# FFN down product with tokens on partitions: scale on GpSimd, activation on ScalarE in the expert steps, no gate transposes

**Trace summary.** How to read it: one execution, slowest core, us unless ns; L and a number is a source line. 1 busy time by engine, 2 the same in 40 slices (tenths; PEclk the granted TensorE clock), 3 DMA queues, 4 the chain that set the end, 5 groups by cost and what they waited for, 6 DMA issues and landing times.

```text
span 1131.3 us, 18730 instructions
## 1 busy us (share of the span) xinstructions
PE 1037.8 (92%) x6530; PEld 626.4 (55%) x6530; DVE 850.2 (75%) x2176; ACT 583.5 (52%) x902; POOL 366.8 (32%) x691
## 2 busy tenths in 40 slices
PE   2788999999989999899998999999999999999997
PEld 2654343278865334348885434336887543433886
DVE  5778888467878888727887888845788788883687
ACT  5744565734363665673345465564435356557342
POOL 5343312234343321222543342213344333122342
PEclk9999999999999999999999999999999999999999
DMA  8290000000158000000128300000013900000002
GB/s 216 68 122 10 2 1 2 20 20 19 62 90 83 2 2 2 2 20 19 38 76 105 37 1 3 1 21 19 1 61 80 113 2 2 1 2 20 20 20 76
DMA packets 49777, 41.32 MB, mean 37 GB/s; under 512 B 9680, under 2 KB 49168, under 8 KB 49680
## 3 DMA queue, kind: packets, MB, share of 16 engines
q1 hardware_dynamic: 49680, 40.08, 19.5%
HBM read 19.74 MB, written 4.19 MB: 21 GB/s over the span
## 4 chain that ended last, share of the span: by engine, by line
PE 66%; DVE 18%; issue 7%; ACT 5%; POOL 3%; SPq 0%; DMA 0%; DVEq 0%; ACTq 0%; POOLq 0%
PE ps_main L1318 20%; PE ps_acc L1318 9%; PE ps_acc L1593 9%; PE ps_spare L1392 9%; PE ps_main L1567 6%; PE ps_spare L1318 6%; DVE mxa L1096 5%; DVE ps_spare L1093 4%; ACT pexp L933 3%; DVE sgf L1139 2%; PE ps_spare L1414 1%; PE ps_spare L1396 1%; POOL hd_lo L752 1%; PE ps_spare L1327 1%; DVE rb L1060 1%
## 5 line engine op out<-in xcount | busy, mean ns | idle before, releaser
L933 ACT ACTIVATE pexp<-ps_main 128x1024 f32<-128x1024 f32 (+3 forms) x384 | 293.2, 809 | 173.0 <-PE ps_main L1567 170.7
L1392 PE MATMUL ps_spare<-ks,qs 96*128 96x512 bf16 (+3 forms) x768 | 228.4, 331 | 31.5 <-DVE mxa L1096 11.7
L1096 DVE TENSOR_REDUCE mxa<-ps_spare 128x1 f32<-128x512 f32 (+2 forms) x304 | 199.7, 686 | 47.8 <-PE ps_spare L1392 27.3
L765 POOL TENSOR_SCALAR_AFFINE_SELECT pexp<-pexp 128x256 f32<-128x256 f32 x256 | 102.2, 407 | 355.8 <-ACT pexp L933 353.6
L1392 PEld LDWEIGHTS ps_spare<-ks,qs 96*128 96x128 bf16 x768 | 71.7, 97 | 218.7 <-DVE mxa L1096 79.8
L1567 PE MATMUL ps_main<-qs,ks 99*128 99x512 bf16 (+3 forms) x768 | 175.4, 327 | 5.0 <-ACT pexp L933 4.6
L1093 DVE CUSTOM_DVE_ANT_0 ps_spare<-ps_spare,causal 128x384 f32<-128x384 f32 (+1 forms) x256 | 157.4, 639 | 19.8 <-PE ps_spare L1392 17.0
L1593 PE MATMUL ps_acc<-pexp,vt 128*32 128x512 f32 (+3 forms) x1536 | 163.9, 498 | 2.6 <-POOL pexp L765 2.4
L773 POOL TENSOR_TENSOR gu_lo<-sgm,gu_hi 128x512 fp32r<-128x512 f32 x64 | 82.8, 1293 | 168.8 <-ACT gu_hi L952 124.7
L952 ACT ACTIVATE gu_hi<-sgm 128x512 fp32r<-128x512 f32 x64 | 40.5, 633 | 125.4 <-DVE sgm L1294 125.4
L1567 PEld LDWEIGHTS ps_main<-qs,ks 99*128 99x128 bf16 x768 | 65.6, 98 | 69.9 <-ACT pexp L933 33.7
(11 more groups left out here) (217 smaller groups left out, 2219.8 us busy)
## 6 DMA issues: line engine op xcount, KB each, us to landing
xr<-in_L_attn_x_dram SPq DMA_DIRECT2D x100, 128.0 KB, 2.2
qs<-qkT SPq DMA_DIRECT2D x96, 128.0 KB, 7.6
out_dram<-x SPq DMA_DIRECT2D x16, 256.0 KB, 2.3
ks<-qkT SPq DMA_DIRECT2D x48, 64.0 KB, 6.0
stage_w<-in_L_attn_w_dram SPq DMA_DIRECT2D x4, 512.0 KB, 5.1
stage_w<-in_L_attn_w_dram SPq DMA_DIRECT2D x1, 1024.0 KB, 6.0
stage_w<-in_L_ffn_gate_w_dram SPq DMA_DIRECT2D x1, 704.0 KB, 6.9
stage_w<-in_L_ffn_up_w_dram SPq DMA_DIRECT2D x1, 704.0 KB, 8.5
```

The lines of the kernel that those rows point to most:

```text
L765: nc.gpsimd.affine_select(out=v, in_=v, compare_op=ALU.is_ge, fill=0.0, base=0, pattern=[[0, 2], [1, P]], channel_multiplier=-1)\
L933: nc.scalar.activation(pexp[:, n % 4, :, 0:w], ps_main[:, 2 * pr:2 * pr + 2, 0:w], ACT.Exp, scale=SCALE).then_inc(exp_done.sem, 1)
L1096: last = nc.vector.reduce_max(dst, ps_spare[:, bank_of(s), 0:nj * kn].rearrange("p (j n) -> p j n", j=nj), AX_X)
L1392: ins = nc.tensor.matmul(o, qs[0:SROWS, c, g * GH + j, (qt - c * CT) * P:(qt - c * CT + 1) * P], ks[0:SROWS, g, k0:k0 + kn], start=True, s ...
```

**Starting point.**

| | before |
|---|---|
| median of 3 runs | 1133.51 us (1132.45 to 1134.74) |
| profiled execution: time, span | 1132.98 us, 1131.3 us |
| PE busy | 1037.8 us (92%) |
| DVE busy | 850.2 us (75%) |
| ACT busy | 583.5 us (52%) |
| POOL busy | 366.8 us (32%) |
| chain that ended last, by engine | PE 66%, DVE 18%, issue 7%, ACT 5%, POOL 3% |

**Task.**

```python
xn = _layernorm(x, axis=-1)
s = _L0_attn_ref(xn, ...)          # attention, then 8 experts, the best 2 of each token
# the FFN, with gate_w, up_w, down_w drawn from {-1, 0, 1}:
g = jnp.einsum('th,ih->ti', xf, gate_w) * gate_s
u = jnp.einsum('th,ih->ti', xf, up_w) * up_s
hdn = jax.nn.silu(g) * u
out = jnp.einsum('ti,hi->th', hdn, down_w) * down_s
x = x + s * _silu(out)
```

**Change tried.** The hidden halves become the stationary operand and the down weights the moving one, so that tokens come out on partitions: eight matmuls of 256 columns per step in place of four of 512. The scale now varies along the columns; it is broadcast to all partitions by DMA. ScalarE copies the product out of its banks, GpSimd multiplies by the scale in expert steps 4 to 7 (counted from 0), ScalarE applies silu one step later. The transposes are gone, and VectorE multiplies from SBUF.

```diff
+GATE_SCALED = {4 + n: divmod(n, 2) for n in range(2 * CHUNKS)}
...
-        down_s = sb("down_s", [P, KD], F32)
+        down_s = sb("down_s", [P, D], F32)
...
-                sp.dma_start(down_s[:, :], fd_s.rearrange("(k p) -> p k", p=P),
-                             allow_slow_non_contiguous=True).then_inc(small_in, 16)
+                sp.dma_start(down_s[:, :], fd_s.partition_broadcast(P)).then_inc(small_in, 16)
...
                     pool_side(BESIDE_EXPERTS.get((n, "b"), []))
+                    if n in GATE_SCALED:
+                        c, u = GATE_SCALED[n]
+                        pool.wait_ge(fd_out.sem, fd_out.at(b, c + 1))
+                        v = gsil[:, c * CT + 2 * u:c * CT + 2 * u + 2, :]
+                        nc.gpsimd.tensor_tensor(v, v, down_s[:, :].rearrange("p (a d) -> p a d", a=1)
+                                                .to_broadcast([P, 2, D]), ALU.mult).then_inc(gscaled.sem, 1)
...
-                    for k in range(KD):
-                        last = nc.scalar.activation(gsT[:, k, c * CH:(c + 1) * CH], ps_acc[:, k, :], ACT.Silu,
-                                                    scale=down_s[:, k:k + 1])
-                    last.then_inc(gsil_done.sem, 1)
+                    for u in range(2):
+                        i = c * CT + 2 * u
+                        last = nc.scalar.activation(gsil[:, i:i + 2, :].rearrange("p t d -> p (t d)"), ps_acc[:, u, :],
+                                                    ACT.Copy)
+                    last.then_inc(fd_out.sem, 1)
+
+                def gate_of(c, u):
+                    i = c * CT + 2 * u
+                    v = gsil[:, i:i + 2, :].rearrange("p t d -> p (t d)")
+                    act.wait_ge(gscaled.sem, gscaled.at(b, 2 * c + u + 1))
+                    nc.scalar.activation(v, v, ACT.Silu).then_inc(gsil_done.sem, 1)
...
                     act_side(BESIDE_EXPERTS.get((n, "b"), []))
+                    if n - 1 in GATE_SCALED:
+                        gate_of(*GATE_SCALED[n - 1])
...
-                    dve.wait_ge(gt_ps.sem, gt_ps.at(b, 2 * c + u + 1))
-                    nc.vector.tensor_tensor(v, v, gate_bank(c, u), ALU.mult).then_inc(gmul_done.sem, 1)
+                    dve.wait_ge(gsil_done.sem, gsil_done.at(b, 2 * c + u + 1))
+                    nc.vector.tensor_tensor(v, v, gsil[:, i:i + 2, :].rearrange("p t d -> p (t d)"), ALU.mult)\
+                        .then_inc(gmul_done.sem, 1)
...
-                        pe.wait_ge(gmul_done.sem, gmul_done.at(b - 1, 2))
+                        pe.wait_ge(xlo_done.sem, xlo_done.at(b, 0))
...
-                            if q == NORM_JOBS - 1:
-                                pe.wait_ge(gmul_done.sem, gmul_done.at(b, 1))
                             turn_norm(b, q, 1)
-                        elif kind == "finish":
...
-                                    ins = nc.tensor.transpose(gate_bank(c, u)[:, (t * KD + k) * P:(t * KD + k + 1) * P],
-                                                              gsT[:, k, i * P:(i + 1) * P], ident[:, :])
...
-                    for k in range(KD):
-                        for s in between[k:k + 1]:
+                    for u in range(2):
+                        for s in between[u:u + 1]:
                             spare_step(s)
-                        ins = three(ps_acc[:, k, :], fdown, hd, lambda a, _: a[:, m, k * P:(k + 1) * P],
-                                    lambda a, _: a[:, j % 2, :], [0], first=(m == 0), last=(m == FM - 1),
-                                    without="a" if whole else None)
+                        for t in range(2):
+                            i = 2 * u + t
+                            ins = three(ps_acc[:, u, t * D:(t + 1) * D], hd, fdown,
+                                        lambda a, _: a[:, j % 2, i * P:(i + 1) * P], lambda a, _: a[:, m, :], [0],
+                                        first=(m == 0 and t == 0), last=(m == FM - 1), without="b" if whole else None)
...
                     if j == 0:
-                        pe.wait_ge(gmul_done.sem, gmul_done.at(b, 0))
+                        if b:
+                            pe.wait_ge(mu_used.sem, mu_used.at(b, 0))
...
-                pe_side([("finish", CHUNKS - 1, u) for u in range(2)])
                 down2(N_EX - 1)
```

More of the change, by code:

```diff
@@ L303, in build @@
         absolutes = pexp[:, 1:3, :, :].rearrange("p a b c -> p (a b c)")[:, 0:FM * D]
-        gsT = gsil[:, :, :].rearrange("p t d -> p (t d)").rearrange("p (k l) -> p k l", k=KD)
         aoT, gu, hd, hmT = [aoT_hi, aoT_lo], [gu_hi, gu_lo], [hd_hi, hd_lo], [hmT_hi, hmT_lo]
@@ L353, in build @@
         fd_ps = count("fd_ps", CHUNKS * FM)
-        gsil_done = count("gsil_done", CHUNKS)
-        gt_ps = count("gt_ps", 2 * CHUNKS)
+        fd_out = count("fd_out", CHUNKS)
+        gscaled = count("gscaled", 2 * CHUNKS)
+        gsil_done = count("gsil_done", 2 * CHUNKS)
         gmul_done = count("gmul_done", 2 * CHUNKS, 1)
@@ L457, in blocks @@
                     t[:, NH * HD:QK].rearrange("p (a r h) -> p a r h", a=1, r=HD))
-        def gate_bank(c, u):
-            return ps_main[:, 2 + u, :] if c else ps_spare[:, 1, :]
         def qkv_bank(i):
@@ L1477, in pe_side @@
                                 pe.wait_ge(shares_done.sem, shares_done.at(b, CHUNKS))
-                            if q == NORM_JOBS - 1:
-                                pe.wait_ge(gmul_done.sem, gmul_done.at(b, 1))
                             turn_norm(b, q, 1)
-                        elif kind == "finish":
[L1482 to L1488, removed]
-                                for k in range(KD):
-                                    ins = nc.tensor.transpose(gate_bank(c, u)[:, (t * KD + k) * P:(t * KD + k + 1) * P],
-                                                              gsT[:, k, i * P:(i + 1) * P], ident[:, :])
-                            ins.then_inc(gt_ps.sem, 1)
                 def down(j, between):
@@ L1502, in down @@
                         else:
-                            pe.wait_ge(gsil_done.sem, gsil_done.at(b, c))
-                    for k in range(KD):
-                        for s in between[k:k + 1]:
+                            pe.wait_ge(fd_out.sem, fd_out.at(b, c))
+                    for u in range(2):
+                        for s in between[u:u + 1]:
                             spare_step(s)
-                        ins = three(ps_acc[:, k, :], fdown, hd, lambda a, _: a[:, m, k * P:(k + 1) * P],
-                                    lambda a, _: a[:, j % 2, :], [0], first=(m == 0), last=(m == FM - 1),
-                                    without="a" if whole else None)
+                        for t in range(2):
[3 more added lines that the diff above has]
+                                        first=(m == 0 and t == 0), last=(m == FM - 1), without="b" if whole else None)
                     ins.then_inc(fd_ps.sem, 1)
-                    for s in between[KD:]:
+                    for s in between[2:]:
                         spare_step(s)
@@ L1590, in body @@
                             elif h == 0:
-                                pe.wait_ge(gsil_done.sem, gsil_done.at(b, CHUNKS))
+                                pe.wait_ge(fd_out.sem, fd_out.at(b, CHUNKS))
                         for j in range(GH):
```

**Effect.** The edit hardly moved the run time (-0.26%).

The changed kernel takes 1130.02 us (median of 15 runs, 1129.33 to 1132.81) against 1133.37 us of the kernel before (15 runs), a ratio of 0.9974 with a 95% interval of 0.9966 to 0.9981. It is faster by about 3 us, less than half of the forecast 7.4, and lies within the forecast range of 1122.5 to 1131.0. The profiled execution has a span of 1128.9 us.

The account below looks back on a forecast made before the run. TensorE was taken to set the pace in the expert stage; of 8.8 us of removed transposes 7.2 to 8.4 would come through, the other terms about nothing, giving 1126.0 us, range 1122.5 to 1131.0.

Parts of the forecast that it names:

- TensorE's queue pays for the transposes: Expert stage: removing sixteen gate transposes a batch takes 2.19 us off TensorE's chain, 8.8 over four; 7.2 to 8.4 arrive.
- the down product in another orientation costs nothing: FFN down product: eight matmuls of 256 columns cost the same as four of 512, 0.94 us a step either way.
- both fit into the gaps: Expert steps: four ScalarE activations (about 0.68 us) and four GpSimd multiplications (about 1.29 us) a batch fit those engines' idle time.
- a late low half: Expert steps: sixteen GpSimd multiplications each delay a low half TensorE awaits, adding 20.7 us, about 1145 us; chance of slower 0.06.

**Why the prediction was wrong.**

The prediction was 1126.0 us, a gain of 7.4 on the 1133.37 us of the kernel before; the change brought 3.35 us, to 1130.02. Direction and range were right, the size was not. The main cause: in two expert steps of each batch GpSimd's new multiplication holds short VectorE instructions until it ends, and what waits for them costs 4.1 us over the kernel, a term that the forecast's sum put at nothing. Where times are compared below, the mark is the start of the silu that ScalarE runs in every expert step.

**Right: TensorE's queue pays for the transposes.** The forecast took 2.19 us a batch off the chain, and 1.8 to 2.2 us of it for real, since VectorE follows closely at a batch's end. From step 14 of one batch to step 0 of the next the changed kernel gains 1.52, 1.71 and 2.40 us on the kernel before, 1.88 in the mean; why the three differ stays open. From step 14 of the last batch to VectorE's last instruction it gains 1.97. That is 7.6 us in all, about the forecast. Less the 4.1 us lost and a start 0.56 us later it leaves 2.9 of the 3.3 us by which VectorE's last instruction ends earlier; the rest are gains of some hundredths of a us between the other steps.

**Right: the down product in another orientation costs nothing.** The forecast set eight matmuls of 256 columns equal to four of 512. The first batch's expert stage starts 0.56 us later than before, and 0.48 us of that is there ahead of the first changed instruction. In three variants with the same down product, the stretch from there to the experts changes by -0.23 to +0.01 us.

**Wrong: "both fit into the gaps".** The forecast looked for gaps on GpSimd and ScalarE alone, found 2.9 and 4.0 us before GpSimd's subtraction, and concluded that a multiplication of 1.29 us fits; the only harm that it priced was a late low half, GpSimd's own work. It does fit there, and in the trace TensorE waits for no GpSimd instruction of the expert steps. But VectorE pays, and the forecast did not look at it: its gaps were those of steps 13 and 14, where the router has long finished. In expert steps 6 and 7 the multiplication runs while VectorE executes the small steps of the router, which picks the experts of each token, and two of these, a subtraction and a product with two operands in SBUF, end when the multiplication ends: 1.25 and about 0.99 us in place of 0.16, in all four batches. The exponential waits for the subtraction, the silu of step 7 for the exponential and its table load (1.28 us each way), VectorE's product of step 7 for that silu. With a gate activation ahead of that silu, 0.5 us more, it slips by 1.6 us. VectorE comes late to the next batch's normalisation, and in step 10 TensorE, which had not waited there, waits about 0.8 us. Each batch loses 0.84 to 0.85 us between steps 6 and 12, the third 1.58: there the next load of x, released by VectorE's late read, also took 3.62 us (the median is 2.2), and TensorE waited another 0.5 us for what depends on it. That makes 4.1 us over the kernel.

The main cause is shown by moving it. With only the multiplications put into steps 4 and 5, ahead of these router steps, both instructions are back at 0.16 us, the wait is gone, and the kernel takes 1125.59 us against 1132.95 of the kernel before, a ratio of 0.9936 where the change has 0.9974: a gain of 7.4 us, as much as the forecast. With only the activations moved to later steps the instructions are still held for 1.26 and 1.00 us, 0.3 us of the wait remain in each batch, and the kernel takes 1127.19 us. With both moved it takes 1124.67 us, within the uncertainty of the first.

The Trainium skill, page "SBUF — State Buffer", says in its section "Who interferes with whom" that a VectorE instruction with two SBUF inputs contends with a GpSimd instruction that reads SBUF, and in its summary of rules for kernel authors that the one which issues second fully blocks until the first is done. The trace agrees: in the third batch the subtraction started 0.05 us after the multiplication and ended 0.01 us after it. By that rule the step of the forecast that had to be checked was not GpSimd's own gaps, but what VectorE does in them.

**What the sum did not hold.** The profiled span is shorter by only 2.4 us: the start is 0.56 us later, and VectorE's last instruction ends 3.3 us earlier (1128.53 to 1125.19 us) but the end of the span follows it by 3.7 us where it was 2.8. Neither lies in changed instructions. In three variants that are the same in both places the first batch's experts start 0.25 and 0.73 us later and 0.41 us earlier than in the kernel before, and the end follows VectorE's last instruction by 2.6, 3.1 and 2.6 us: both vary between kernels whose instructions there are the same.

**What to carry to other kernels.**

Before moving elementwise work to GpSimd, list what VectorE runs at those moments, and look for short instructions with two SBUF operands that feed a dependent chain: here one of 0.16 us took 1.25 us beside a GpSimd instruction of 1.29. Place the GpSimd work where VectorE reads from PSUM or does nothing urgent: beside the moved multiplications VectorE's product from PSUM kept its 0.69 us, and one or two steps earlier were worth 4 us. When a saving on the busiest engine arrives only in part, look in both traces for instructions of one shape whose duration has changed: a held instruction was counted as busy here and appeared in no list of waits.

**What the hardware showed unexpectedly.**

An instruction of 128x4 elements took 1.25 us instead of 0.16, eight times its length, beside a GpSimd instruction of 1.29 us. Two SBUF operands are not the only case: the router's addition of a constant (128x4, one tensor input) ended within 0.03 us of the GpSimd instruction beside it in all eight places in both kernels, after 0.30 us or, beside GpSimd's subtraction, about 0.58 us:

```profile
813.52 0.58 DVE L1190 TENSOR_SCALAR rs<-rs 128x4 f32<-128x4 f32 x1
...
812.78 1.30 POOL L772 TENSOR_TENSOR gu_lo<-sgm,gu_hi 128x512 fp32r<-128x512 f32 x1 [4.25 <-ACT gu_hi L964]
```

How long it takes alone no run shows. A reciprocal with one tensor input passed within a multiplication in 0.18 us.

A hold also appears at the batch boundary. VectorE's closing product, which now reads gate values from SBUF where it read PSUM, took 1.12 us instead of 0.68 once in each of the first three batches, while GpSimd ran the next batch's rotary products (the position encoding of queries and keys); in the last batch, where none follow, all four took 0.68. From PSUM it took 0.68 to 0.69 us in all sixteen cases, also in the three that ran beside those rotary products. This cost was read from the two traces and not isolated by a run.
